# Softmax division after the weighted sum, and quarters of a 3x3 local attention that overlap

## The chip, the cores and the metric

The kernel runs on the 8 cores of one Trainium2 chip. Each core takes 2 of the 16 images and works alone. The metric is the device time of the slowest core in microseconds (us). The kernel before took 649.60 us, the median of three runs (649.56 to 666.09). One profiled execution took 650.21 us; its slowest core has a span of 648.4 us from its first to its last instruction, and all times "at" some microsecond below count from the start of that span.

## The reference

Layer 0 is an attention of every pixel over its own 3x3 neighbourhood, with 8 heads of 8 channels. `_conv` is a convolution, `_bn` a scale and shift per channel, `_unfold` collects the 9 neighbours of a pixel.

```
q = relu(_bn(_conv(x, wq, 0)));  v = _bn(_conv(x, wv, 0))
k = relu(_bn(_conv(x, wk, 1)))                       # 3x3
kp = (_unfold(k, 3, 1) + pos).reshape(B, heads, cph, 9, H, W)
attn = softmax((q.reshape(B, heads, cph, 1, H, W) * kp).sum(axis=2), axis=2)
out = (attn[:, :, None] * unfold_v).sum(axis=3).reshape(B, C, H, W)
x1 = relu(_bn(out))
```

Layer 1 is an attention of all 4096 pixels of an image over each other, with 32 channels:

```
f = theta(x1)^T phi(x1);  y = softmax(f, axis=-1) g(x1)
result = Ww y + bw + x1
```

## The kernel before

**Layout.** The two images of a core lie side by side on the partitions (64 channels each). Layer 0 goes over the 4096 pixels in 8 chunks of 512 and 4 quarters of 1024. An engine takes its instructions in the order in which they are written, and semaphores join the engines, so the order in the code is the order on the chip.

**Layer 0, one quarter u.** TensorE (PE) makes q (`q_piece`, L518), and k and v in pieces (`kv_piece`, L532: 6 pieces for a chunk of k, 1 for one of v). One piece is a pair of matmuls, one for each image, that write different halves of a PSUM bank. ScalarE (ACT) moves k and v out to `kp` and `vp`. VectorE (DVE) forms the 9 products of q with a shifted k plus pos (`prod`, L346), PE sums each over a head's channels (`headsums`, L550) into the logits. Then comes the softmax: maximum `lmax` and difference `lsub` on DVE (L358, L362), exp on ACT, sum `lsum`, reciprocal `lrcp` and division on DVE (L369, L373, L376). `attn` is split into two float16 parts (`attn_hi` on ACT L468, `attn_lo` on DVE L380). For each of 18 steps (9 taps, two halves) PE spreads the weights of a head over its channels (`spread`, L567 and L568, 8 matmuls into one of two PSUM banks), DVE multiplies by the shifted v (`av`, L397), and GpSimd (POOL) adds the 9 taps into `acc` (L508). ACT turns `acc` into x1 (`finish_x1`, L438).

The 18 steps of quarter u carry the products of quarter u+1, one before every second `av`, and on PE pieces of k and v to fill in. The softmax of u+1 starts when all 18 are done. In the last quarter PE adds the 9 taps of the last chunk itself, in a PSUM bank with an identity matrix (`accumulate`, L577).

**Between the layers.** PE projects x1 to theta and phi (`project`, L61) and to g (`project_g`, L69). ACT and DVE split theta and phi in a high and a low part (L76, L84), and 48 copies on SP's DMA queue (`copy_near`, L113) lay the parts out for the first image.

**Layer 1.** There are 16 blocks of 512 queries. For each a "slot" phase finds the row maxima: 32 slots, each a matmul (L810) into one of four PSUM banks and a maximum over 512 columns on DVE (`tmax`, L963). The maxima are negated (`nmax`, L970), transposed on PE (L819) and copied by ACT (L925). Then 32 tiles of scores (L898), exp on ACT (L950), and the weighted sums (L844). The slots of block g+1 run inside block g, `LEAD` = 8 slots ahead; the slots of block 0 and the first 8 of block 1 run ahead of all tiles.

Of the kernel before, what the change touches and what calls it, by code (L numbers as in the profile page):

```python
# [45 lines left out]
G_BANKS = (3, 4, 0, 1)  # L46
# [75 lines left out]
class Both:  # L122


    def __init__(self, nc, ctx):
# [31 lines left out]
        self.near_in = [sem(f"near_in{i}") for i in range(COPY_SEMS)]  # L157
        self.far_in = sem("far_in")
# [23 lines left out]
def layer0_attention(nc, block, x, consts, both):  # L182
# [4 lines left out]
    with ExitStack() as ctx:  # L187
# [3 lines left out]
        def sem(name):  # L191
# [8 lines left out]
        weights_headsum = sb("weights_headsum", [P, (2 * K + 2) * C + 64])  # L200
        weights = weights_headsum[:, 0:(2 * K + 2) * C].rearrange("p (s n) -> p s n", n=C)
        wq, wk, wv = weights[:, 0, :], weights[:, 1:1 + 2 * K, :], weights[:, 1 + 2 * K, :]
        headsum = weights_headsum[:, (2 * K + 2) * C:].rearrange("p (s n) -> p s n", s=2)
# [27 lines left out]
        acc = sb("acc", [P, 2, CH])  # L231
        ps = both.ps
        SPREAD, CONV, QBANK, ACCBANK = 3, 5, 6, 0

# [8 lines left out]
        kv_done = sem("kv_done")  # L243
        kv_free = sem("kv_free")
# [7 lines left out]
        sum_ready = sem("sum_ready")  # L252
        rcp_ready = sem("rcp_ready")
        attn_ready = sem("attn_ready")
# [11 lines left out]
        KV = [("k", 0), ("k", 1), ("k", 2), ("v", 0), ("v", 1), ("k", 3), ("v", 2), ("k", 4), ("v", 3), ("k", 5),  # L266
              ("v", 4), ("k", 6), ("v", 5), ("k", 7), ("v", 6), ("v", 7)]

        def kv_count(kind, c):

            return KV.index((kind, c)) + 1

        LOW_AFTER = (1, 3, 5, 7, 10, 12)

        def spread_bank(n):

            return SPREAD + n % 2 if n < 2 * TAPS * (QUARTERS - 1) else SPREAD - 1 + n % 3

        @block.sync
        def _(sp):  # L280
# [11 lines left out]
            for c in range(X_RING, CHUNKS):  # L292
                sp.wait_ge(kv_done, max(kv_count("k", c - X_RING), kv_count("v", c - X_RING)))
                sp.wait_ge(q_done, c - X_RING + 1)
                load(c)
# [4 lines left out]
        def _(dve):  # L300
# [34 lines left out]
            def products(u, taps):  # L335

                dve.wait_ge(q_ready, 2 * u + 2)
                for t in taps:
                    dy, dx = t // K, t % K
                    n = TAPS * u + t  # L340
                    if dx == 0 and dy != 1:

                        dve.wait_ge(kv_free, kv_count("k", min(2 * u + 1 + (dy == 2), CHUNKS - 1)))
# [9 lines left out]
            for u in range(QUARTERS):  # L353
                if u == 0:
                    products(0, range(TAPS))
# [8 lines left out]
                if u == 0:  # L364
                    dve.wait_ge(sel_in, 16)
# [755 lines left out]
```

## Time and profile before

| stretch of the span (us) | what | PE busy | DVE busy | POOL busy | granted PE clock |
|---|---|---|---|---|---|
| 0 to 51.50 | start, quarter 0 up to its softmax | 36.84 | 24.69 | 5.31 | 0.97 |
| 51.50 to 84.95 | steps of quarter 0, softmax of 1 | 29.55 | 30.82 | 20.39 | 0.99 |
| 84.95 to 120.70 | steps of quarter 1, softmax of 2 | 32.03 | 30.81 | 20.39 | 0.92 |
| 120.70 to 152.20 | steps of quarter 2, softmax of 3 | 27.73 | 29.90 | 20.32 | 0.95 |
| 152.20 to 198.60 | steps of quarter 3, slots of block 0 | 43.16 | 40.41 | 13.68 | 0.83 |
| 198.60 to 224.40 | block 0 | 25.80 | 20.67 | 19.42 | 0.91 |
| 224.40 to 642.50 | blocks 1 to 15 | 415.68 | 311.46 | 335.81 | 1.00 |

The profiled execution took 650.21 us with a span of 648.4 us. Busy time says how long an engine had an instruction running, not that it was at its peak. A granted clock of 1.00 is 2.4 GHz and 0.50 is 1.2 GHz; a value between is a mean over the stretch. Over the whole span PE is busy 94%, DVE 76%, POOL 67% and ACT 50%.

### The profile page before, as it was taken

To read this page: it belongs to the slowest core of one execution; us is meant where nothing else is said; L and a number is where in the kernel's file an instruction comes from. 1 tells how busy PE (TensorE), PEld (TensorE's weight loads), DVE (VectorE), ACT (ScalarE), POOL (GpSimd) and SP (SyncE) were. 2 spreads that over 40 slices of the span, in tenths; PEclk is the share of its full clock that TensorE was granted. 3 is DMA by queue.
4 is the path that set the end of the run, shared out by engine and by line. 5 is a ranking of instruction groups with operands and counts; after the bars stand their busy time and mean duration, and the time that the engine had idled before them with its cause. 6 is when DMAs were issued, how large, how long until landed. Compare 5 with 4: busy or idle time off the path is not lost.

```text
span 648.4 us, 10865 instructions; the slowest of 8 cores (644.4 to 648.4 us)
## 1 busy us (share of the span) xinstructions
PE 612.5 (94%) x4164; PEld 338.6 (52%) x4164; DVE 490.1 (76%) x781; ACT 323.6 (50%) x608; POOL 435.3 (67%) x218
## 2 busy tenths in 40 slices
PE   3899979788999999999999999999999999999996
PEld 1334445356556555555655555555555655555432
DVE  2379988999798777777777777777877777777454
ACT  2131311315105656566665656656666665656763
POOL 3005647395303988989788897978989788897900
PEclk9999979899967999999999999999999999999999
DMA  8231100002482000000000000000000000000000
GB/s 171 47 76 39 40 1 2 2 2 54 106 180 52 1 1 9 10 1 10 1 10 8 2 9 1 10 0 10 9 2 9 0 9 10 1 9 1 10 8 9
DMA packets 6803, 15.04 MB, mean 23 GB/s; under 512 B 1568, under 2 KB 1568, under 8 KB 6560
## 3 DMA queue, kind: packets, MB, share of 16 engines
q1 hardware_dynamic: 6464, 14.05, 9.7%
q8 instruction: 33, 0.54, 0.3%
q10 hardware_dynamic: 288, 0.31, 0.2%
q14 instruction: 18, 0.15, 0.1%
HBM read 5.96 MB, written 2.10 MB: 12 GB/s over the span
## 4 chain that ended last, share of the span: by engine, by line
PE 85%; DVE 9%; issue 2%; ACT 2%; DMA 1%; SPq 0%; DVEq 0%; ACTq 0%
PE ps L844 25%; PE ps L898 21%; PE ps L810 19%; PE ps L532 6%; PE ps L550 2%; PE ps L856 2%; PE ps L567 2%; DVE av L397 2%; DVE tmax L963 2%; DVE prod L346 2%; PE ps L568 2%; DMA xw<-in_x 1%; PE ps L577 1%; PE ps L819 1%; PE ps L865 1%
## 5 line engine op out<-in xcount | busy, mean ns | idle before, releaser
L963 DVE TENSOR_REDUCE tmax<-ps 128x1 f32<-128x512 f32 x512 | 316.2, 683 | 93.0 <-PE ps L810 92.9
L950 ACT ACTIVATE prob<-ps 128x512 f32<-128x512 f32 x512 | 262.0, 616 | 128.7 <-PE ps L898 128.1
L898 PE MATMUL ps<-th,ph 100*128 100x512 f32 x512 | 214.0, 422 | 1.9 <-ACT prob L950 1.6
L810 PE MATMUL ps<-ph,th 96*128 96x512 f32 x512 | 210.1, 418 | 1.6 <-DVE tmax L963 1.2
L844 PE MATMUL ps<-prob,gt 128*32 128x512 f32 x1024 | 167.1, 598 | 0.0
L898 PEld LDWEIGHTS ps<-th,ph 100*128 100x128 f32 x512 | 96.9, 190 | 94.5 <-issue 63.7
L810 PEld LDWEIGHTS ps<-ph,th 96*128 96x128 f32 x512 | 100.6, 197 | 26.5 <-DVE tmax L963 6.9
L774 POOL TENSOR_TENSOR sums_early<-prob 128x1024 f32<-128x1024 f32 x30 | 71.1, 2371 | 61.6 <-DVE sum_last L977 36.6
L777 POOL TENSOR_TENSOR sums_late<-sums_late,prob 128x1024 f32<-128x1024 f32 x45 | 107.5, 2389 | 6.5
L774 POOL TENSOR_TENSOR sums_late<-prob 128x1024 f32<-128x1024 f32 x45 | 106.9, 2374 | 0.1
L777 POOL TENSOR_TENSOR sums_early<-sums_early,prob 128x1024 f32<-128x1024 f32 x30 | 71.6, 2385 | 13.9 <-ACT prob L950 11.6
L844 PEld LDWEIGHTS ps<-prob,gt 128*32 128x32 f32 x1024 | 34.8, 109 | 80.1 <-issue 47.7
L508 POOL TENSOR_TENSOR acc<-acc,av 128x512 f32<-128x512 f32 x49 | 62.4, 1273 | 11.9 <-DVE av L397 5.6
L847 PE MATMUL ps<-sums_early,ones 128*32 128x512 f32 x128 | 60.9, 598 | 0.0
L847 PE MATMUL ps<-sums_late,ones 128*32 128x512 f32 x128 | 60.7, 598 | 0.0
L508 POOL TENSOR_TENSOR acc<-av 128x512 f32<-128x512 f32 x7 | 8.9, 1274 | 76.1 <-DVE av L397 50.1
L532 PE MATMUL ps<-xw,weights_headsum 128*64 128x512 f32 x224 | 59.4, 649 | 0.2
L397 DVE TENSOR_TENSOR av<-ps,vp 128x512 f32<-128x512 f32 x72 | 46.6, 685 | 12.0 <-PE ps L568 11.0
L346 DVE SCALAR_TENSOR_TENSOR prod<-kp,pos,ps 128x1024 f32<-128x1024 f32 x36 | 45.5, 1274 | 4.2 <-PE ps L550 2.5
L567 PE MATMUL ps<-attn_hi,sel 128*128 128x128 f16 x288 | 38.9, 225 | 10.1 <-DVE attn_lo L380 8.5
L567 PEld LDWEIGHTS ps<-attn_hi,sel 128*128 128x128 f16 x288 | 28.0, 100 | 33.6 <-DVE av L397 13.1
L568 PE MATMUL ps<-attn_lo,sel 128*128 128x128 f16 x288 | 38.5, 224 | 0.0
(82 smaller groups left out, 449.7 us busy)
## 6 DMA issues: line engine op xcount, KB each, us to landing
xw<-in_x SPq DMA_DIRECT2D x16, 297.0 KB, 5.8
out_dram<-osb SPq DMA_DIRECT2D x16, 128.0 KB, 2.3
th<-kp SPq DMA_DIRECT2D x16, 64.0 KB, 2.0
ph<-kp SPq DMA_DIRECT2D x16, 64.0 KB, 2.0
th<-kp SPq DMA_DIRECT2D x2, 512.0 KB, 5.5
ph<-kp SPq DMA_DIRECT2D x2, 512.0 KB, 8.6
sel_f<-in_sel SPq DMA_DIRECT2D x1, 512.0 KB, 12.5
th<-xw SPq DMA_DIRECT2D x8, 64.0 KB, 2.0
```

Of the source, the lines that this page charges most:

```text
L397: nc.vector.tensor_tensor(av[:, n % AV_RING, :].rearrange("p (a b) -> p a b", b=W), ps[:, spread_bank(n), :].rearrange("p (a b) -> p a b", ...
L508: nc.gpsimd.tensor_tensor(acc[:, n % 2, :], first_term, av[:, slot, :], ALU.add).then_inc(av_free, 2 if t == 1 else 1)
L532: mm = nc.tensor.matmul(ps[C * i:C * i + C, CONV, :].rearrange("p (a b) -> p a b", b=W), wk[:, s, :] if kind == "k" else wv, xw[:, c % X_R ...
L567: nc.tensor.matmul(out, sel[:, grp, :], attn_hi[:, t, :], start=True, stop=False)
L774: nc.gpsimd.tensor_tensor(sums(d), a, b, ALU.add).then_inc(four_added, 1)
L777: nc.gpsimd.tensor_tensor(sums(d), sums(d), c, ALU.add).then_inc(six_added, 1)
L810: nc.tensor.matmul(ps[:, ring_bank("slot", n), :], th[j][0:KR, q0:q0 + P], ph[j][0:KR, (k // 4) * CH:(k // 4 + 1) * CH], start=True, stop= ...
L844: nc.tensor.matmul(ps[CI * (t % 3):CI * (t % 3) + CI, SUMS, :], gt[:, t, g // CHUNKS * CI:(g // CHUNKS + 1) * CI], prob[:, prob_slot(g, t) ...
L847: nc.tensor.matmul(ps[KR:P, SUMS, :], ones[:], z, start=(s == 0), stop=(s == STEPS - 1)).then_inc(pv_done, 1)
L898: nc.tensor.matmul(ps[:, n % SCORE_BANKS, :], ph[j][0:KR + ROWS, t * P:(t + 1) * P], th[j][0:KR + ROWS, cols], start=True, stop=True).then ...
L950: nc.scalar.activation(prob[:, prob_slot(g, t), :], ps[:, (MT * g + t) % SCORE_BANKS, :], ACT.Exp).then_inc(exp_done, 1)
L963: nc.vector.tensor_reduce(tmax[:, m % 2, k % 4, k // 4:k // 4 + 1], ps[:, ring_bank("slot", n), :], AX_X, ALU.max).then_inc(max_free, 1)
```

## The change

- **Division last.** The softmax weights are no longer divided. `attn` holds the exponentials, and these are split and spread. POOL adds the 9 taps of exponentials in four steps (`sum_of_taps`), DVE takes one reciprocal of 128 columns inside the steps of the quarter (before step `RCP_AT` = 6), PE spreads it in float32 (`spread_inverse`, twice a quarter), ACT copies it to `inv_sum`, and POOL multiplies the finished `acc` by it (`scaled`).
- **Overlapped quarters.** Maximum and difference of quarter u+1 come before step 16 of quarter u (`HOLD`), the products before the steps in `PRODUCT_AT`, and the k pieces follow `FILLS`.
- **q and v side by side.** One `qv_piece` issues the two q matmuls on partitions 0 to 63 and the two v matmuls on 64 to 127; v gets a turn in the two spread banks and no longer shares a bank with k.
- **Shared last sum.** Of the last chunk POOL adds taps 0 to 4 and PE taps 5 to 8; PE then adds POOL's sum (`add_pool_sum`, after slot 3), and DVE multiplies by the inverse (`scale_last`, after slot 0).
- **Fewer early slots.** 4 slots of block 1 instead of 8 run ahead of block 0, the transposition of the maxima comes after 3 of them, and block 0 takes 4 more (`TWO_AFTER`). 24 of the 32 g projections move into the slot phase.
- Five matmuls on zeros run on PE before the first input arrives. The two low far copies get a semaphore of their own and go first.

DVE around the softmax of a quarter, before:

```order
L346 SCALAR_TENSOR_TENSOR prod<-kp,pos,ps 128x1024
L397 TENSOR_TENSOR av<-ps,vp 128x512 x2
L358 TENSOR_REDUCE lmax<-ps 128x64 x2
L362 TENSOR_TENSOR lsub<-ps,lmax 128x9x64 x2
L369 TENSOR_REDUCE lsum<-attn 128x64 x2
L373 RECIPROCAL lrcp<-lsum 128x64 x2
L376 TENSOR_TENSOR attn<-attn,lrcp 128x9x64 x2
L380 SCALAR_TENSOR_TENSOR attn_lo<-attn,attn_hi 128x9x64 x2
```

and now:

```order
L368 SCALAR_TENSOR_TENSOR prod<-kp,pos,ps 128x1024
L413 TENSOR_TENSOR av<-ps,vp 128x512 x3
L378 TENSOR_REDUCE lmax<-ps 128x64 x2
L382 TENSOR_TENSOR lsub<-ps,lmax 128x9x64 x2
L413 TENSOR_TENSOR av<-ps,vp 128x512 x2
L392 SCALAR_TENSOR_TENSOR attn_lo<-attn,attn_hi 128x9x64 x2
```

Sum, reciprocal and division have left this place, and two `av` now stand between the difference and `attn_lo`.

POOL in the last quarter (`acc` is the sum of the taps), before:

```order
L508 TENSOR_TENSOR acc<-acc,av 128x512 x7
L508 TENSOR_TENSOR acc<-av 128x512
L508 TENSOR_TENSOR acc<-acc,av 128x512 x7
L755 UNCONDITIONAL_BRANCH
L758 MEMSET ph 4x4096
```

and now:

```order
L530 TENSOR_TENSOR lsub<-attn 128x512
L533 TENSOR_TENSOR lsub<-lsub 128x256
L536 TENSOR_TENSOR lsub<-lsub 128x128
L539 TENSOR_TENSOR lsum<-lsub,attn 128x128
L554 TENSOR_TENSOR acc<-av 128x512
L554 TENSOR_TENSOR acc<-acc,av 128x512 x7
L558 TENSOR_TENSOR acc<-acc,inv_sum 128x512
L570 TENSOR_TENSOR acc<-av 128x512
L570 TENSOR_TENSOR acc<-acc,av 128x512 x3
L871 UNCONDITIONAL_BRANCH
L874 MEMSET ph 4x4096
```

POOL has gained the four sums ahead of the taps, the multiplication behind them, and four additions of the last chunk.

DVE from the last `av` into the slots of block 0, before:

```order
L397 TENSOR_TENSOR av<-ps,vp 128x512 x5
L958 UNCONDITIONAL_BRANCH
L963 TENSOR_REDUCE tmax<-ps 128x1 x4
L84 SCALAR_TENSOR_TENSOR xw<-ps,consts,kp 128x512
L963 TENSOR_REDUCE tmax<-ps 128x1 x4
L84 SCALAR_TENSOR_TENSOR xw<-ps,consts,kp 128x512
L963 TENSOR_REDUCE tmax<-ps 128x1 x24
L970 TENSOR_REDUCE nmax<-tmax 128x4
```

and now:

```order
L413 TENSOR_TENSOR av<-ps,vp 128x512 x5
L1084 UNCONDITIONAL_BRANCH
L1089 TENSOR_REDUCE tmax<-ps 128x1
L426 TENSOR_TENSOR acc<-ps,inv_sum 128x512
L1089 TENSOR_REDUCE tmax<-ps 128x1 x3
L84 SCALAR_TENSOR_TENSOR xw<-ps,consts,kp 128x512
L1089 TENSOR_REDUCE tmax<-ps 128x1 x4
L84 SCALAR_TENSOR_TENSOR xw<-ps,consts,kp 128x512
L1089 TENSOR_REDUCE tmax<-ps 128x1 x24
L1096 TENSOR_REDUCE nmax<-tmax 128x4
```

The product with the inverse (`acc<-ps,inv_sum`) has moved in behind the first slot.

The core of the diff:

```diff
+        HOLD = 16
+        PRODUCT_AT = (2, 3, 5, 6, 8, 9, 11, 12, 13)
+        FILLS = (0, 1, 0, 1, 1, 0, 1, 1, 0, 1, 0, 1, 1, 0, 0, 0, 0, 0)
...
                 for i in range(2 * TAPS):
-                    if i % 2 == 0 and u + 1 < QUARTERS:
-                        products(u + 1, [i // 2])
+                    if i == RCP_AT:
+                        dve.wait_ge(tree_step, 4 * (u + 1))
+                        nc.vector.reciprocal(lrcp[:], lsum[:]).then_inc(rcp_ready, 1)
+                    if i in PRODUCT_AT and u + 1 < QUARTERS:
+                        products(u + 1, [PRODUCT_AT.index(i)])
+                    if i == HOLD and u + 1 < QUARTERS:
+                        max_and_subtract(u + 1)
...
+        def scale_last(dve):
+            dve.wait_ge(last_acc_mm, 1)
+            dve.wait_ge(inv_ready, 2 * QUARTERS)
+            nc.vector.tensor_tensor(acc[:, 1, :], ps[:, ACCBANK, :], inv_sum[:, 1, :],
+                                    ALU.mult).then_inc(last_scaled, 1)
...
+            def sum_of_taps(u):
+                pool.wait_ge(exp_ready, 2 * u + 2)
+                nc.gpsimd.tensor_tensor(lsub[:, 0:4, :], attn[:, 0:4, :], attn[:, 4:8, :],
+                                        ALU.add).then_inc(tree_step, 1)
...
             for n in range(CHUNKS - 1):
+                if n % 2 == 0:
+                    sum_of_taps(n // 2)
...
+                pool.wait_ge(av_free, TAPS * (n + 1))
+                pool.wait_ge(inv_ready, n + 1)
+                nc.gpsimd.tensor_tensor(acc[:, n % 2, :], acc[:, n % 2, :], inv_sum[:, n % 2, :],
+                                        ALU.mult).then_inc(scaled, 1)
...
+            def qv_piece(c):
...
+                if c >= 4:
+                    free_spread_bank(c // 2 - 2, "v", c % 2)
                 for i in range(2):
+                    q = nc.tensor.matmul(
                         ps[C * i:C * i + C, QBANK + c % 2, :].rearrange("p (a b) -> p a b", b=W),
-                        wq, xw[:, c % X_RING, i, 1:1 + CR, 1:1 + W], start=True, stop=True)
+                        wq, xw[0:C, c % X_RING, i, 1:1 + CR, 1:1 + W], start=True, stop=True)
+                for i in range(2):
+                    v = nc.tensor.matmul(
+                        ps[C * i:C * i + C, v_bank(c), :].rearrange("p (a b) -> p a b", b=W),
+                        wv, xw[C:P, c % X_RING, i, 0:CR, 1:1 + W], start=True, stop=True)
...
+            def add_pool_sum():
+                pe.wait_ge(av_free, TAPS * (CHUNKS - 1) + POOL_TAPS)
+                nc.tensor.matmul(ps[:, ACCBANK, :], both.const["ident"], acc[:, 1, :],
+                                 start=False, stop=True).then_inc(last_acc_mm, 1)
...
                 for i in range(2 * TAPS):
...
                     spread(u, *divmod(i, TAPS))
-                    if i % 2 == 1 and not last:
-                        headsums(u + 1, i // 2)
+                    if i in (8, 11):
+                        spread_inverse(u, int(i == 11))
+                    if i - 1 in PRODUCT_AT and not last:
+                        headsums(u + 1, PRODUCT_AT.index(i - 1))
+                    if u < QUARTERS - 2:
+                        fill(FILLS[i])
+                        if i == 14:
+                            qv_piece(2 * u + 4)
+                        if i == 15:
+                            fill(1)
+                        if i == 17:
+                            fill(1)
+                            qv_piece(2 * u + 5)
+                            fill(2)
...
+        FIRST_LEAD, ROW_AT = 4, 3
+        TWO_AFTER = (3, 9, 15, 21)
```

## Rows read from the trace of the kernel before

**Rows 1.** Timeline of DVE: start, duration in us, operation; attn_lo of each quarter.
```profile
50.02 1.43 DVE L380 SCALAR_TENSOR_TENSOR attn_lo<-attn,attn_hi 128x576 f16<-128x576 f32 x2
...
83.31 1.43 DVE L380 SCALAR_TENSOR_TENSOR attn_lo<-attn,attn_hi 128x576 f16<-128x576 f32 x2
...
119.11 1.43 DVE L380 SCALAR_TENSOR_TENSOR attn_lo<-attn,attn_hi 128x576 f16<-128x576 f32 x2
...
150.70 1.43 DVE L380 SCALAR_TENSOR_TENSOR attn_lo<-attn,attn_hi 128x576 f16<-128x576 f32 x2
```

**Rows 2.** Timeline of the slots: first maxima, negated maxima, their transposition, block 0.
```profile
172.97 2.48 DVE L963 TENSOR_REDUCE tmax<-ps 128x1 f32<-128x512 f32 x4 [2.17 <-PE ps L810]
...
193.89 0.19 DVE L970 TENSOR_REDUCE nmax<-tmax 128x4 f32<-128x32 f32 x1
...
196.82 1.09 PE L819 MATMUL ps<-consts,nmax 128*100 128x128 f32 x4
...
198.59 0.80 PE L898 MATMUL ps<-th,ph 100*128 100x512 f32 x1 [0.25 <-ACT th L925]
```

**Rows 3.** Chain that ended last, pieces by start and duration; steps of quarter 0.
```profile
55.40 0.57 PE ps L550 x16
55.98 1.01 PE ps L532 x4
57.99 0.57 PE ps L550 x16
...
165.98 0.91 PE ps L577 x2
```

**Rows 4.** Timeline of DVE at the softmax of quarter 1.
```profile
76.00 1.41 DVE L358 TENSOR_REDUCE lmax<-ps 128x64 f32<-128x576 f32 x2
77.33 1.41 DVE L362 TENSOR_TENSOR lsub<-ps,lmax 128x576 f32<-128x576 f32 x2
```

**Rows 5.** Timeline of the start: first q and k, second k, first products, first maximum.
```profile
10.48 1.97 PE L518 MATMUL ps<-xw,weights_headsum 128*64 128x512 f32 x4 [10.48 <-DMA xw<-in_x]
...
12.22 7.09 PE L532 MATMUL ps<-xw,weights_headsum 128*64 128x512 f32 x24
...
20.27 5.37 PE L532 MATMUL ps<-xw,weights_headsum 128*64 128x512 f32 x24
...
26.60 4.86 DVE L346 SCALAR_TENSOR_TENSOR prod<-kp,pos,ps 128x1024 f32<-128x1024 f32 x4 [0.34 <-ACT kp L415]
...
42.30 1.42 DVE L358 TENSOR_REDUCE lmax<-ps 128x64 f32<-128x576 f32 x2 [0.77 <-PE ps L550]
```

**Rows 6.** Busy time by stretch: span, PE, PEld, DVE, ACT, POOL (instructions), PE clock, DMA.
```profile
26.00:28.00 2.00, 0.00 (x0) 0.00 (x0) 1.62 (x3) 0.46 (x1) 0.00 (x0) 1.00 0.00 0
...
30.00:32.00 2.00, 2.00 (x16) 0.49 (x16) 1.46 (x2) 0.00 (x0) 0.00 (x0) 0.50 0.03 8
```

**Rows 7.** Timeline of DVE in quarter 2, where PE has little to fill in.
```profile
133.84 1.27 DVE L346 SCALAR_TENSOR_TENSOR prod<-kp,pos,ps 128x1024 f32<-128x1024 f32 x1
135.03 1.28 DVE L397 TENSOR_TENSOR av<-ps,vp 128x512 f32<-128x512 f32 x2
```

**Rows 8.** Timeline of POOL: seven dependent additions of 512 columns, one of 1024.
```profile
155.70 9.77 POOL L508 TENSOR_TENSOR acc<-acc,av 128x512 f32<-128x512 f32 x7
...
204.41 2.40 POOL L774 TENSOR_TENSOR sums_early<-prob 128x1024 f32<-128x1024 f32 x1 [24.96 <-ACT prob L950]
```

**Rows 9.** Timeline of PE: slots with g between at low clock, slot and score in block 0.
```profile
185.54 0.77 PE L810 MATMUL ps<-ph,th 96*128 96x512 f32 x1
...
186.39 0.77 PE L810 MATMUL ps<-ph,th 96*128 96x512 f32 x1
...
204.41 0.40 PE L810 MATMUL ps<-ph,th 96*128 96x512 f32 x1
204.65 0.40 PE L898 MATMUL ps<-th,ph 100*128 100x512 f32 x1
```

**Rows 10.** Timeline of SP's queue: the last of the 48 near copies.
```profile
182.38 0.57 SPq L113 DMA_DIRECT2D ph<-xw  x1
```

More of the change, by code:

```diff
@@ L351, in products, with max_and_subtract @@
                         op0=ALU.add, op1=ALU.mult).then_inc(prod_ready, 1)
-            for u in range(QUARTERS):
-                if u == 0:
-                    products(0, range(TAPS))
+            def max_and_subtract(u):
                 dve.wait_ge(prod_free, TAPS * (u + 1))
@@ L484, in _ @@
                         high_part(nc, act, both, c)
-                    copy_g(nc, act, both, 2)
-                    for c in range(4, 6):
-                        high_part(nc, act, both, c)
+                    high_part(nc, act, both, 4)
+                    copy_inverse(u, 0)
+                    high_part(nc, act, both, 5)
+                    copy_inverse(u, 1)
                     finish_x1(6)
@@ L541, in fill @@
+                                          start=(s == 0), stop=(s == 2 * K - 1))
+                if s == 2 * K - 1:
+                    mm.then_inc(k_done, 1)
+            todo = [(c, s) for c in range(CHUNKS) for s in range(2 * K)]
             def fill(n):
                 for _ in range(n):
-                    kv_piece(*todo.pop(0))
+                    k_piece(*todo.pop(0))
             def headsums(u, t):
@@ L614, in _ @@
                     project(nc, pe, both, 3)
-                    for n in range(16, 24):
+                    for n in range(8):
                         project_g(nc, pe, both, n // 4, n % 4)
-                    pe.wait_ge(both.gt_ready, 2)
+                    pe.wait_ge(av_ready, 2 * TAPS * u)
                 pe.wait_ge(lo_ready, 2 * (u + 1))
@@ L742, in _ @@
             for low, to, rows, source in copies(both, 1):
-                sp.dma_start(to[rows, :].bitcast(F32), (both.low if low else both.high)[source, :].bitcast(F32))\
-                    .then_inc(far_in, 16)
+                if low:
+                    sp.dma_start(to[rows, :].bitcast(F32), both.low[source, :].bitcast(F32))\
+                        .then_inc(both.far_low_in, 16)
+            for low, to, rows, source in copies(both, 1):
+                if not low:
+                    sp.dma_start(to[rows, :].bitcast(F32), both.high[source, :].bitcast(F32)).then_inc(far_in, 16)
             for g in range(BLOCKS):
@@ L937, in _ @@
             high_part(nc, act, both, 7)
-            copy_g(nc, act, both, 3)
+            for k in range(1, 4):
+                copy_g(nc, act, both, k)
             row_of_maxima(0)
@@ L1016, in _ @@
                 reduce_slot(n)
+                if n == SCALE_AFTER_SLOT:
+                    both.scale_last(dve)
                 if n in LOW_AFTER_SLOT:
@@ L1020, in _ @@
             negated_maxima(0)
-            for n in range(SLOTS, SLOTS + LEAD):
+            for n in range(SLOTS, SLOTS + FIRST_LEAD):
                 reduce_slot(n)
```

316 lines of the change are left out of this document (184 added, 132 removed).

## The prediction

> **What bounds the kernel now.** I read the table of stretches first. In blocks 1 to 15 PE is busy throughout and the change does not touch them, so what is decided is decided before block 1. Next I read the timeline of DVE for marks: the first spread of a quarter starts where `attn_lo` ends, at 51.45, 84.74, 120.54 and 152.13 [rows 1], and block 0 starts with its first scores at 198.59 [rows 2]. The quarters thus take 33.29, 35.80 and 31.59 us, and from quarter 2 to block 0 it is 78.05.
>
> The chain of waits shows PE as the bound in the steps of quarters 0 and 1: headsum 0.57, a piece of k 1.01, and a period of 2.59, which leaves 0.50 for each of two spreads [rows 3]. The reader is to see that no wait lies between these pieces. Then the steps end, and the softmax runs from 76.00 to 84.74, 8.74 us in which DVE, ACT and DVE follow each other and PE soon has nothing to do [rows 1, 4].
>
> **The start.** The first q takes 1.97 and the first k 7.09, the second k 5.37 [rows 5]; a piece of the size of q takes 1.01 [rows 3]. The slow first pieces cost 0.96 + 1.72 = 2.68. The matmuls on zeros run ahead of the input, which arrives at 10.48, and should take this slow phase on themselves. But they end before the input is there, and in this trace a pause of 2 us from 26 to 28 was followed by a granted clock of 0.50, which is 1.2 GHz, at 30 to 32 [rows 6]. So the gain lies between 0 and 2.68. I take 1.9, nearer to the upper end because the pause is shorter if the zeros run at low speed. From the first maximum at 42.30 to the first spread it is 9.15 now [rows 5, 1]. Afterwards PE has two q and v tiles and six pieces of k there, 2 x 1.01 + 5.37 = 7.4. The softmax beside it is shorter: maximum and difference 2.75 [rows 4], two passes on ACT, and `attn_lo` 1.43, together some 6. The gain is 1.75.
>
> **Quarters 0 and 1.** PE has 18 spreads of 0.50, 9 headsums of 0.57, 12 pieces of 1.01, two q and v tiles, and two spreads of the inverse. Such a spread is four float32 matmuls of 128 columns, as many columns as one `accumulate`, 0.91 [rows 3]. A q and v tile is bounded by 1.01, if its four matmuls run side by side, and 2.02, if q and v follow each other. I take 1.01: two matmuls of half width take hardly longer than one of full width (1.01 and 0.91 [rows 3]), so the array does work in halves, though the rows show that for columns only. Sum: 9.0 + 5.1 + 12.1 + 2.0 + 1.8 = 30.0. One wait is new. The second v tile needs the bank that the `av` of step 16 frees, and that stands behind maximum and difference: on DVE 0.64 + 2.75 + 0.64 = 4.0 after spread 15, on PE 3.0 of work. Behind it PE's last two pieces and the next quarter queue. So 31.1 each, and 6.9 is gained on 33.29 + 35.80.
>
> DVE has 9 x 1.19 + 18 x 0.64 [rows 7] + 2.75 + 1.43 and a reciprocal, 27.3, and is not the bound here; sum and division cost it nothing any more. ACT's two more copies of the inverse in a quarter lie in its idle time.
>
> Here the Trainium skill speaks against the change: "TensorEngine Tiling (Array Packing)", section "Key Properties", says that a change of the tiling mode drains the engine. The row agrees so far that a lone piece takes 1.01 and one in a run of six 5.37 / 6 = 0.90 [rows 3, 5]. By that rule a new mode for 8 tiles adds, as an estimate, 8 x 0.11 = 0.9 to the sum; without it the sum stays.
>
> **From quarter 2 to block 0.** Here POOL becomes the bound. A dependent addition of 512 columns takes 9.77 / 7 = 1.40, and 1024 columns 2.40 [rows 8]. On the line through both, the four sums of 512, 256, 128 and 128 columns take 3.4. A quarter is then 16 x 1.40 + 2 x 1.40 + 3.4 = 28.6, below 31.1, so POOL keeps pace in quarters 0 and 1 and ends chunk 3 some 0.4 after quarter 2 starts. Quarter 2 is the first without pieces, DVE needs 27.3, and from here POOL never pauses: two times four sums, 6.8; 24 additions and 3 products for chunks 4 to 6, 37.8; four additions of the last chunk, 5.6. With the 0.4 it ends at 50.6. DVE and PE are through with the last step and their own taps at about 27.3 + 19 = 46, and PE stands at `add_pool_sum`, with project 6 and all slots after the fourth behind it; DVE stands at `scale_last` with 31 slots behind it.
>
> Then PE adds, 0.91. DVE took 193.89 - 172.97 = 20.92 for 32 slots and two low parts [rows 2]; a slot less (0.62) and the product more (0.64) leave it at that. From `nmax` to the scores it was 4.70, because eight slots stood there; transposition, copy and start are 198.59 - 196.82 = 1.77 of it [rows 2], so 1.96 with `nmax`. Sum 50.6 + 0.91 + 20.9 + 1.96 = 74.4 against 78.05: 3.65 gained. If the new products and sums on POOL cost less, PE's 46 decides, and up to 4.5 more is gained; if they cost more, all of it is lost first here.
>
> Two losses. PE stands still for some 4 us before `add_pool_sum`, and a low clock may follow as in [rows 6]: the addition then takes 0.91 more, and if it lasts, a slot with a g projection takes 0.85 (185.54 to 186.39 [rows 9]) where DVE needs 0.62, for 20 slots 4.6. I take 0.9, from 0 to 5.5. At full clock the 24 g projections hide behind DVE's 0.62 a slot. Block 0 has 4 slots more, 0.24 each from slot to score [rows 9]: 0.95, from 0 to 4 x 0.62.
>
> SP's near copies now begin some 3.5 later in quarter 3, since ACT reaches the high parts only after x1 of chunk 5, which waits for POOL. The last was issued at 182.38, 30.3 after the quarter's first spread [rows 10]; now some 34, and slot 28 asks for it at about 43. So this costs nothing with 7 us to spare. The same late x1 stops DVE at its first low part for under 2 us, within the wait for POOL.
>
> **Sum.** -1.9 - 1.75 - 6.9 - 3.65 + 0.9 + 0.95 = -12.35 on the profiled execution's 650.21, so 637.9. That execution is 0.6 above the median of 649.60, so I predict **637.3 us**.
>
> **Rivals.** *Slower: POOL is the bound everywhere.* No row shows a multiplication on POOL or an addition over `attn`. There are 16 sums and 7 products. If each took as long as the widest addition, 2.40 and a gap of 0.13, a quarter of POOL would be 22.4 + 6 x 2.53 = 37.6; to the end of the last chunk that makes 3 x 37.6 + 5 x 2.53 + 12 x 1.40 = 142 where the sum above has 2 x 31.1 + 50.6 = 113, and the time would be 666. It decides from (12.3 + 5.0 of slack in two quarters) / 23 = 0.75 us more for each. Against it: same instruction, at most 512 columns. The Trainium skill, "GPSIMD Engine Reference", section "Engine selection", puts elementwise work on VectorE, as GpSimd is about twice as slow; the trace agrees with 1.40 against 0.64 [rows 8, 7]. Chance 0.05.
>
> *Less: q and v follow each other, or the slots stay at low clock.* The first adds 1.01 for 8 tiles, all on PE's way: 645. The second adds 4.6: 642. For it speaks that the slots run at 0.85 already now where the clock is low [rows 9]. Chance 0.25.
>
> *More: no low clock and no bank wait.* The start gains 2.68 and not 1.9, the wait of 1.1 in two quarters and the 0.9 at `add_pool_sum` fall away, and block 0 hides its slots: 637.3 - 0.8 - 2.2 - 0.9 - 0.95 = 632.5. Chance 0.20.
>
> **How the numbers follow.** The forecast has 0.50, with a range of its own from 634.5 to 641. Two per cent, about what a measurement here tells from no change, is 13.0 us, so the line is at 636.6. Below it lie the case "more" and somewhat under half of the forecast: 0.20 + 0.23 = 0.43. Slower by over 2% is most of the first rival, 0.04. Within 2% is the rest, 0.53. The range from 631.5 to 645 holds all but the first rival, the edge of "more" and part of "less".
>
> **What would show it.** Right: PE without a pause in quarters 0 and 1, a period near 31.1, a quarter 2 near 27; POOL busy without a gap from the start of quarter 2 to `add_pool_sum`, which waits for it; DVE idle between slot 0 and `scale_last`. Wrong: a q and v tile of 2 us; a period above 33; PE waiting for `inv_sum` copies or for k; POOL products of 2 us; DVE not idle at `scale_last`, which would mean that POOL is not the bound; a low clock in quarter 2, where PE is busy for only 16 of 27 us.

## The result, and the profile after

The changed kernel takes 643.85 us, the median of four runs (642.99 to 645.50), where the kernel before takes 649.58. The ratio is 0.9917, with a 95% interval of 0.989 to 0.9943. So it is faster by 5.4 to 5.7 us, less than half of the 12.3 that the prediction summed up (637.3), and by less than the 2% that a measurement here tells from no change. Some executions of any of these kernels have the cores of one die at a lower clock throughout and take longer; the times given for kernels here and below are medians without them, while the ratios of four experiments (high parts first, all four edits, six zeros, no zeros) still hold some.

The profiled execution took 644.33 us. Its cores differ by 5 us (columns: span, mean granted clock of PE):

```profile
core 3: 642.5 us, clock 0.971
...
core 5: 637.7 us, clock 0.985
```

The slowest core sets the time, and it is one that lost the clock at the start and again in the slots. The terms of the prediction, on core 3 (all times in us; the differences add up to the 6.5 by which the span of 642.5 is over the 636.05 that the prediction's terms give for it):

| stretch | predicted | measured | difference |
|---|---|---|---|
| to the first product | 24.70 | 25.81 | +1.1 |
| first maximum to first spread | 7.4 | 7.05 | -0.35 |
| quarter 0 | 31.1 | 32.83 | +1.73 |
| quarter 1 | 31.1 | 32.83 | +1.73 |
| quarter 2 to the product that ends the last chunk | 52.4 | 53.1 | +0.7 |
| from there to the negated maxima | 20.9 | 22.38 | +1.5 |
| negated maxima to the first score | 1.96 | 2.07 | +0.1 |
| block 0 and the rest | 450.76 | 450.72 | 0 |

**The end of a quarter.** The timelines of DVE, POOL and PE at the end of quarter 0 (start, duration, operation, number of instructions; in brackets the idle time before and what ended it):

```profile
78.34 2.99 DVE L392 SCALAR_TENSOR_TENSOR attn_lo<-attn,attn_hi 128x576 f16<-128x576 f32 x2
82.05 1.29 DVE L413 TENSOR_TENSOR av<-ps,vp 128x512 f32<-128x512 f32 x2 [0.72 <-PE ps L651]
```

```profile
77.70 3.03 POOL L554 TENSOR_TENSOR acc<-acc,av 128x512 f32<-128x512 f32 x2 [1.99 <-DVE av L413]
80.80 1.67 POOL L558 TENSOR_TENSOR acc<-acc,inv_sum 128x512 f32<-128x512 f32 x1
82.43 1.28 POOL L530 TENSOR_TENSOR lsub<-attn 128x512 f32<-128x512 f32 x1
```

```profile
77.76 0.65 PE L584 MATMUL ps<-xw,weights_headsum 64*64 64x512 f32 x2 [1.07 <-DVE av L413]
77.78 0.65 PE L588 MATMUL ps<-xw,weights_headsum 64*64 64x512 f32 x2
...
78.78 1.94 PE L602 MATMUL ps<-xw,weights_headsum 128*64 128x512 f32 x8
81.39 0.23 PE L650 MATMUL ps<-attn_hi,sel 128*128 128x128 f16 x1 [0.67 <-DVE attn_lo L392]
```

The two `attn_lo` take 2.99 where they took 1.43 [rows 1], and beside them POOL's multiplication takes 1.67 where one with no `attn_lo` beside it takes 1.27. PE's wait of 1.07 for the bank of the second v tile is the one that was forecast, and q and v do run side by side: 77.76 to 78.78 is 1.02 for a tile. The 0.67 in front of the first spread is new: there PE is done and waits for `attn_lo`.

**The spreads.** PE in quarter 1, the first matmul of a spread and the headsum behind it:

```profile
86.17 0.23 PE L650 MATMUL ps<-attn_hi,sel 128*128 128x128 f16 x1
...
86.72 0.65 PE L619 MATMUL ps<-prod,weights_headsum 128*32 128x128 f32 x16
...
88.31 0.23 PE L650 MATMUL ps<-attn_hi,sel 128*128 128x128 f16 x1
...
89.31 0.64 PE L619 MATMUL ps<-prod,weights_headsum 128*32 128x128 f32 x16
```

A spread that stands alone takes 0.55 (86.17 to 86.72), two in a row take 1.00 (88.31 to 89.31), so a group costs 0.10 and each spread in it 0.45. In the kernel before they came in twos [rows 3]; now most stand alone. From start to start of PE's instructions quarter 1 is: spreads 9.5, headsums 5.2, pieces of k 12.15, inverse 2.0, q and v 2.05, and waits of 1.07 (bank), 0.67 (`attn_lo`) and 0.16 (a product): 32.8.

**The start.** PE on core 3 and on core 0:

```profile
1.65 6.08 PE L681 MATMUL ps<-yn 128*128 128x512 f32 x10 [1.65 <-POOL yn L176]
10.41 0.65 PE L584 MATMUL ps<-xw,weights_headsum 64*64 64x512 f32 x2 [2.68 <-DMA xw<-in_x]
...
11.43 7.07 PE L602 MATMUL ps<-xw,weights_headsum 128*64 128x512 f32 x24
```

```profile
10.23 0.65 PE L584 MATMUL ps<-xw,weights_headsum 64*64 64x512 f32 x2 [1.77 <-DMA xw<-in_x]
...
11.26 5.37 PE L602 MATMUL ps<-xw,weights_headsum 128*64 128x512 f32 x24
```

The zeros end at 7.73 on core 3, PE then stands still for 2.68, and the first six pieces take 7.07, as long as before [rows 5]; the granted clock at 12 to 14 us is 0.50 there. On the other seven cores they take 5.37.

**The last chunk and the slots.** POOL's last additions, PE's addition of their sum, DVE's first slot, product and slots:

```profile
162.02 4.09 POOL L570 TENSOR_TENSOR acc<-acc,av 128x512 f32<-128x512 f32 x3
```

```profile
166.16 1.13 PE L674 MATMUL ps<-acc,consts 128*128 128x512 f32 x2
```

```profile
164.53 0.69 DVE L1089 TENSOR_REDUCE tmax<-ps 128x1 f32<-128x512 f32 x1 [2.17 <-PE ps L927]
167.33 0.69 DVE L426 TENSOR_TENSOR acc<-ps,inv_sum 128x512 f32<-128x512 f32 x1 [2.11 <-PE ps L674]
...
180.46 0.69 DVE L1089 TENSOR_REDUCE tmax<-ps 128x1 f32<-128x512 f32 x1 [0.16 <-PE ps L927]
...
189.71 0.19 DVE L1096 TENSOR_REDUCE nmax<-tmax 128x4 f32<-128x32 f32 x1
```

POOL ends at 166.11, which is 51.9 after quarter 2 started (forecast 50.6). PE starts to add its sum 0.05 later, and at full clock: the addition takes 1.13, where 0.91 more for a low clock stood in the forecast. In the slots the clock falls at 175, and DVE then waits 0.16 for each slot, as in [rows 9]: 25.2 from slot 0 to the negated maxima, against 23.46 on the two cores that held the clock.

**The clock in quarter 2.** PE busy, granted clock, DMA share and GB/s on core 3, then on core 4:

```profile
122.00:126.00 4.00, 2.66 (x44) 0.78 0.00 0
126.00:130.00 4.00, 4.00 (x59) 0.80 0.00 0
```

```profile
122.00:126.00 4.00, 3.23 (x52) 1.00 0.00 0
126.00:130.00 4.00, 3.50 (x60) 1.00 0.02 6
```

The prediction named a low clock in quarter 2 as a sign of being wrong, and on five of the eight cores it came. Quarter 2 takes 29.8 there, against 29.28 on the three cores that held the clock, and POOL's sum ends 51.9 after its start in place of 51.3.

### The profile page after: what moved, and what is told of

It reads as the page before. It is cut to its first block, busy times and chain, and to the rows that moved or that the text cites. A ratio compares the mean times of both kernels' runs of the same rounds, so it can differ in the third digit from the quotient of the medians.

```text
span 642.5 us, 11040 instructions; the slowest of 8 cores (637.2 to 642.5 us)
## 1 busy us (share of the span) xinstructions
PE 615.0 (96%) x4230; PEld 346.0 (54%) x4230; DVE 481.8 (75%) x762; ACT 328.2 (51%) x616; POOL 463.5 (72%) x245
## 4 chain that ended last, share of the span: by engine, by line
PE 83%; DVE 9%; issue 2%; POOL 2%; ACT 2%; DMA 1%; SPq 0%; DVEq 0%; POOLq 0%; ACTq 0%
PE ps L961 25%; PE ps L1023 22%; PE ps L927 19%; PE ps L602 6%; PE ps L619 2%; DVE prod L368 2%; PE ps L973 2%; DVE av L413 2%; PE ps L650 2%; DVE tmax L1089 2%; DMA xw<-in_x 1%; PE ps L936 1%; PE ps L651 1%; PE ps L982 1%; PE ps L658 1%
## 5 line engine op out<-in xcount | busy, mean ns | idle before, releaser
L602 PE MATMUL ps<-xw,weights_headsum 128*64 128x512 f32 x192 | 50.2, 639 | 0.0
L650 PE MATMUL ps<-attn_hi,sel 128*128 128x128 f16 x288 | 40.5, 227 | 4.8 <-DVE attn_lo L392 2.6
L651 PE MATMUL ps<-attn_lo,sel 128*128 128x128 f16 x288 | 40.1, 225 | 0.0
L530 POOL TENSOR_TENSOR lsub<-attn 128x512 f32<-128x512 f32 x4 | 5.1, 1270 | 39.0 <-ACT attn L488 39.0
```

Source lines behind the costliest of these rows:

```text
L602: mm = nc.tensor.matmul(ps[C * i:C * i + C, CONV, :].rearrange("p (a b) -> p a b", b=W), wk[:, s, :], xw[:, c % X_RING, i, row:row + CR, c ...
L650: nc.tensor.matmul(out, sel[:, grp, :], attn_hi[:, t, :], start=True, stop=False)
```

## The experiments

Each kernel is the changed one with the edit that is shown. Ratios are to the kernel before, run beside each series; its median went from 649.6 to 650.3 between the series, so a difference of under 1 us between two of these kernels is not read from the times alone.

**GpSimd pauses at `attn_lo`.**

```diff
                     pool.wait_ge(av_ready, TAPS * n + t + 1)
+                    if t == 7 and n in (1, 3, 5):
+                        pool.wait_ge(lo_ready, n + 3)
```

> The changed kernel, but GpSimd holds back the seventh addition of chunks 1, 3 and 5 until both attn_lo of the next quarter are written. In the changed kernel two attn_lo took 2.99 us where GpSimd added beside them (78.34 to 81.33) and 1.43 in the kernel before, where it did not. Theory 'the two engines slow each other': attn_lo is back at 1.43 to 1.5, the additions at 1.27 to 1.40 and the multiplication at 1.3 (from 1.67); quarters 0 and 1 shrink by 0.67 each, the time in which PE waited for attn_lo (32.83 to 32.2), quarter 2 by up to 1.5 (29.76 to 28.3). GpSimd starts its last two additions some 1.5 later and gets 0.8 of that back, so in quarter 3, where it never pauses, it ends later by up to 0.7 against the start of quarter 2 less the 0 to 0.6 of gaps: the total is 0.7 to 1.5 below the changed kernel's 643.85, some 642.7. Rival 'attn_lo is slow for its own reason' (its inputs come late from ACT, or its new place): attn_lo stays near 3.0 and the total rises by up to 1.5.

Measured: 644.36 us, ratio 0.991 (0.9893 to 0.9926), no gain where 642.7 was expected. Core 3, DVE and POOL:

```profile
78.02 1.43 DVE L392 SCALAR_TENSOR_TENSOR attn_lo<-attn,attn_hi 128x576 f16<-128x576 f32 x2
...
146.66 0.75 DVE L84 SCALAR_TENSOR_TENSOR xw<-ps,consts,kp 128x512 fp32r<-128x512 f32 x1 [3.64 <-ACT kp L76]
```

```profile
79.58 2.68 POOL L556 TENSOR_TENSOR acc<-acc,av 128x512 f32<-128x512 f32 x2 [4.20 <-DVE attn_lo L392]
82.34 1.27 POOL L560 TENSOR_TENSOR acc<-acc,inv_sum 128x512 f32<-128x512 f32 x1
...
115.67 1.28 POOL L530 TENSOR_TENSOR lsub<-attn 128x512 f32<-128x512 f32 x1
...
162.05 4.08 POOL L572 TENSOR_TENSOR acc<-acc,av 128x512 f32<-128x512 f32 x3
```

At the end of quarters 0 and 1 both engines are back at their own speed (1.43, and 1.27 for the multiplication), which settles the cause: they slow each other. At the end of quarter 2 POOL is further behind, earlier additions still run beside `attn_lo`, and the two take 2.36. From first spread to first spread quarters 0 and 1 take 32.09 in place of 32.83: the wait of 0.67 is gone. Quarter 2 takes 28.65 in place of 29.85, but here all cores hold the clock, so 0.57 of this is the clock and 0.63 is left for the pause.

So quarter 3 starts 3.0 earlier (141.08 against 144.07 on core 3, where the input also came 0.32 earlier), and nothing of it arrives: slot 0 comes at 164.57, POOL ends at 166.13. DVE stands still for 3.64 at its first low part. That wait leads over ACT's high part and x1 of chunk 5, which stands ahead of it on ACT, to POOL's multiplication. POOL is late because the pause holds it: it stands idle for 4.20 and 3.80 at the end of quarters 0 and 1 (1.99 each in the changed kernel), and begins the sums of quarter 2, from where on it hardly pauses, at 115.67 where it was 115.26. A kernel in which the quarters shrink and POOL is not held was not run.

**High parts ahead of x1, with the pause.**

```diff
-                if u > 0:
+                if u > 0 and not last:
                     finish_x1(2 * u - 1)
...
                         high_part(nc, act, both, c)
+                    finish_x1(2 * u - 1)
                     high_part(nc, act, both, 4)
```

> The kernel with GpSimd's pause at attn_lo, and on ACT the high parts of chunks 0 to 3 ahead of x1 of chunk 5, no longer behind it. With the pause alone quarter 3 began 3.0 us earlier on core 3 (140.94 against 143.93) and slot 0 was reduced at the same time (164.57 against 164.53): VectorE stood idle for 3.64 before its first low part, which waits for ACT's high part, which stands behind x1 of chunk 5, which waits for GpSimd. Theory 'GpSimd reaches VectorE by way of x1': the idle time of 3.64 is gone, slot 0 comes at 20.1 to 20.6 after the start of quarter 3, some 2.5 to 3 earlier than with the pause alone; but GpSimd's last sum still ends at 166.1 on such a core, PE waits 2 to 3 for it, and the total stays at 643.9 to 644.4. Rival 'VectorE and PE alone set the end, GpSimd's last sum has room': the product moves with slot 0, and the total is 641.5. Second rival 'the idle time has another cause': it stays at 3 to 4 us, and so does slot 0.

Measured: 645.8 us, ratio 0.9971 (0.9943 to 1.0). Core 0, DVE and POOL:

```profile
161.99 0.69 DVE L1092 TENSOR_REDUCE tmax<-ps 128x1 f32<-128x512 f32 x1 [1.65 <-PE ps L930]
168.52 0.69 DVE L426 TENSOR_TENSOR acc<-ps,inv_sum 128x512 f32<-128x512 f32 x1 [5.84 <-PE ps L677]
```

```profile
162.27 4.09 POOL L573 TENSOR_TENSOR acc<-acc,av 128x512 f32<-128x512 f32 x3
```

The first theory holds as to the place: the wait of 3.64 is gone, slot 0 comes 20.85 after `attn_lo` (23.6 with the pause alone on core 3), and all of it is lost in front of the product, where DVE now stands for 5.84, since POOL's sum ends at 166.36. With the pause POOL is the bound from quarter 2 on. But the time was expected at 643.9 to 644.4 and is 1.4 above that. One part shows on cores 0 and 1, where the clock falls while PE waits for POOL, and its addition takes twice as long:

```profile
166.41 2.07 PE L677 MATMUL ps<-acc,consts 128*128 128x512 f32 x2 [2.88 <-POOL acc L573]
```

This is the loss of 0.9 that the prediction feared at `add_pool_sum`: the granted clock is 0.50 from 166 to 168, and the product comes 27.4 after `attn_lo`, where it is 26.4 on four other cores, and with the pause alone on five. What the rest of the 1.4 is stays open.

**Three taps of the last chunk on GpSimd.**

```diff
-        POOL_TAPS = 5
+        POOL_TAPS = 3
```

> The changed kernel with three taps of the last chunk summed on GpSimd and six on PE, in place of five and four. GpSimd has two additions of 1.40 less and ends 2.7 earlier; PE has two more of 0.93. Theory of the trace of the changed kernel 'at this place GpSimd and PE are nearly even' (PE waited 0.25 us for GpSimd's sum): the product moves by -0.25 to +0.3, and the total stays at 643.6 to 644.2. The prediction's theory 'GpSimd alone is the bound by 4 us': the product comes 2.5 earlier, and the total is 641.5.

Measured: 645.6 us, ratio 0.9925 (0.9908 to 0.9942); by the ratios no difference to the changed kernel can be told. POOL's sum ends 2.3 ahead of slot 0 and no longer 1.6 behind it, yet the product comes 24.15 after `attn_lo` of quarter 3 in place of 23.4, later than the 0.3 that was expected at most: PE's two more additions delay slot 0 by 1.1. The prediction's own theory, POOL as the bound by 4 us, would have brought the product 2.5 earlier. At this place POOL and PE with DVE were nearly even; with the other kernels' gains missing, relief for POOL alone is worth nothing.

**Slots 0 to 3 ahead of the product.**

```diff
-        SCALE_AFTER_SLOT = 0
+        SCALE_AFTER_SLOT = 3
```

> The changed kernel, but VectorE reduces slots 0 to 3 before the product that ends the last chunk, and not slot 0 alone. In the changed kernel it stood idle for 2.11 us before that product, with PE's slots 1 to 3 ready at 164.9 to 165.7 and GpSimd's sum at 166.1. Theory 'GpSimd's last sum bounds this place, and VectorE's 20.9 us of slots behind it are a chain': three reductions (1.88) go into the idle time, the product starts at the same time or up to 0.3 later, and the negated maxima come 1.6 to 1.9 earlier: total 642.1. Rival 'what comes behind is not VectorE's chain' (the near copies of the last chunk, or x1 of it): the reductions wait for PE later instead, and the total stays at 643.9.

Measured: 642.1 us, ratio 0.9884 (0.9862 to 0.9907). Core 3:

```profile
159.78 2.48 DVE L1089 TENSOR_REDUCE tmax<-ps 128x1 f32<-128x512 f32 x4 [2.18 <-PE ps L927]
162.59 0.69 DVE L426 TENSOR_TENSOR acc<-ps,inv_sum 128x512 f32<-128x512 f32 x1 [0.32 <-PE ps L674]
164.16 0.75 DVE L84 SCALAR_TENSOR_TENSOR xw<-ps,consts,kp 128x512 fp32r<-128x512 f32 x1 [0.89 <-ACT kp L76]
```

The idle time of 2.11 before the product shrinks to 0.32, as expected, but 0.89 of it comes back at the next low part, which waits for ACT's high part of chunk 6. From slot 0 to the negated maxima it is 22.64 on the cores at full clock, 0.82 less than 23.46. The time fell by more than that, 1.75. Five of the eight cores held the clock here and two did in the changed kernel, which may be the rest; that the edit caused this is not shown.

**All four edits, and the same without the pause.** The first has the edits of the four kernels above, the second lacks the two lines of the pause.

> The kernel with the pause and the high parts first, and GpSimd relieved at its end: three taps of the last chunk there and six on PE, and slots 0 to 3 reduced before the product. Theory 'GpSimd, from quarter 2 on never idle, is what ate the time that the quarters gave': with two additions (2.8) taken from it its sum ends at 163.4 on a core like core 3 of the changed kernel; slot 0 comes 21.2 to 21.7 after quarter 3's start, at 162.2, the product at 164.8 to 165.2 in place of 167.33, and three of the slots behind it are done, worth 0.8 as measured: 2.9 to 3.3 below the changed kernel, total 640.7. Rival 'what is gained ahead of the slots is lost in them' (near copies, low clock): the interval from slot 0 to the negated maxima grows above 25 us on most cores, and the total stays above 643.

Measured: 641.1 us (640.7 expected), ratio 0.988 (0.9846 to 0.9915). Slot 0 comes 21.9 after `attn_lo`, the product 24.4 after it (163.11 on core 3, POOL's sum ends at 161.13), and the interval from slot 0 to the negated maxima is 22.29 to 22.33 on all eight cores.

> The kernel with all four edits but without GpSimd's pause at attn_lo: high parts first, three taps on GpSimd, slots 0 to 3 ahead of the product. Theory 'the slowing of attn_lo costs its own time as soon as GpSimd is not the bound behind it': quarters 0, 1 and 2 are back at 33.07, 32.83 and 29.2 to 29.8 in place of 31.5 to 31.9, 32.10 and 29.36, quarter 3 to the product stays at 24.4, and the total is 1.9 to 2.6 above all four edits: 643.3. Rival 'what the pause gives is lost behind it, as when it stood alone': the total is that of all four edits, 641.2.

Measured: 644.3 us (two executions, no ratio). The quarters are back at 32.83, 32.83 and 29.85. The time is 3.1 above all four edits, but not all of that is the pause: in the profile three cores, the slowest three, lost the clock at the start (first six pieces 7.07 in place of 5.37), and with all four edits none did. From the first spread of quarter 0 to the negated maxima it is 138.6 to 138.8 on core 3 and on the three slowest, against 136.9 to 137.0 on all eight cores with the pause. So the pause, worth nothing alone, is worth some 1.8 us, 0.57 of it by the clock in quarter 2, as soon as POOL is relieved behind it and x1 is out of DVE's way. That it stops short of the 2.7 by which the quarters shrink is seen in quarter 3: up to the product it takes 24.4 with the pause and 23.45 to 23.6 without.

**Matmuls between the slots.**

```diff
                     max_slot(4 * c + i)
+                    if c >= 2:
+                        if c == 2 and i == 0:
+                            pe.wait_ge(low_ready, CHUNKS - 1)
+                        nc.tensor.matmul(ps[:, SUMS, 0:256], th[0][0:KR, i * P:(i + 1) * P],
+                                         ph[0][0:KR, 0:256], start=True, stop=True)
```

> The changed kernel with one more matmul of 256 columns on PE in each of slots 8 to 31 of block 0's maxima (its result is overwritten unread). In the changed kernel six of eight cores fell to a granted clock of 0.50 in this stretch, where PE has pauses between the slots, and VectorE then waited 0.16 for each: 25.0 us from slot 0 to the negated maxima against 23.46 on two cores. Theory 'PE's pauses bring the low clock': more cores hold 1.00, the interval is 23.5 on most, block 0 starts without low clock, total 0.5 to 1.5 lower, 642.9. Rival 'the clock falls whatever PE does here': as many cores fall, a slot at low clock then takes 0.97 in place of 0.85, the interval is 27 and the total 646.

Measured: 642.4 us, ratio 0.9883 (0.9863 to 0.9902). Core 1, stretches of the slots (PE busy, granted clock, DMA share, GB/s), the changed kernel first:

```profile
172.00:176.00 4.00, 3.33 (x16) 0.80 0.44 108
176.00:180.00 4.00, 4.00 (x16) 0.50 0.92 206
```

```profile
172.00:176.00 4.00, 3.44 (x23) 1.00 0.46 113
176.00:180.00 4.00, 4.00 (x29) 1.00 0.96 216
```

On all eight cores the interval is 23.13 to 23.48 now, against two of eight; the work that PE does for nothing costs nothing, since DVE sets the pace. The clock still falls behind 186, where PE waits for the first row of maxima.

**The start: six matmuls on zeros, and none.**

```diff
-            for _ in range(5):
+            for _ in range(6):
```

> The changed kernel with six matmuls on zeros ahead of the input in place of five, 1.22 us more. On core 3 of the changed kernel the zeros ended at 7.73, PE stood still for 2.68 until the input was there, the granted clock fell to 0.50 at 12 to 14 us and the first six pieces of k took 7.07; on the other cores the pause was 0 to 2.10, no fall, and the pieces took 5.37. Theory 'the pause decides': no core has a pause above 1.5, none has a low clock before 20 us, all have 5.37; a core that had the long pause gains 1.7, a core without a pause starts its first q up to 1.2 later. The slowest core sets the time, so the total falls by 0 to 1.5, some 643.2. Rival 'the granted clock at the start is chance': some core still shows 7.07 after a pause of 1.5 or less, and the total stays at 643.9.

Measured: 644.2 us, ratio 0.9934 (0.9905 to 0.9962). Core 2:

```profile
1.65 7.24 PE L681 MATMUL ps<-yn 128*128 128x512 f32 x12 [1.65 <-POOL yn L176]
10.84 0.65 PE L584 MATMUL ps<-xw,weights_headsum 64*64 64x512 f32 x2 [1.94 <-DMA xw<-in_x]
...
11.86 7.07 PE L602 MATMUL ps<-xw,weights_headsum 128*64 128x512 f32 x24
```

Three cores lost the clock, after pauses of 2.27, 1.94 and 1.91. The input came later on them, so the pause was no shorter. In another kernel a core kept 5.37 after a pause of 2.83, so pauses of 1.9 to 2.8 end both ways. No core with a shorter pause lost the clock in any profile. The expectation that no core would lose it missed; chance is part of it.

In the second kernel the loop with its matmul is removed.

> The changed kernel without the matmuls on zeros ahead of the input, as in the kernel before. Theory 'the zeros take the slow phase on themselves': the first product comes 16.1 us after the first q on every core (as in the kernel before, 10.48 to 26.60), against 13.70 on most cores of the changed kernel and 15.40 on those that lost the clock in the pause; the total rises by 0.7 to 2.4, some 645.6. Rival 'the first matmuls are slow for want of data or weights, not of clock': 13.7 on most cores, and the total stays at 643.9.

Measured: 645.7 us, ratio 0.9953 (0.9922 to 0.9984). The first product comes 15.26 to 16.22 after the first q on the eight cores, against 13.70 on seven cores of the changed kernel. The zeros are worth some 2 us, and the rival of late data or weights is out. What makes the first matmuls slow is not seen in the clock's row: without zeros the granted clock reads 1.00 from 10 to 16 us, while a first q matmul takes 1.12 in place of 0.65.

**Maximum and difference one step later, with the pause.**

```diff
-        HOLD = 16
+        HOLD = 17
```

> The kernel with GpSimd's pause, and maximum and difference of the next quarter one step later, behind the multiplication of step 16, which frees the bank of the second v tile. Theory of the prediction 'the wait for this bank, 1.07 on PE, is on the path of quarters 0 and 1': the wait is gone, and a quarter takes 1.0 less than with the pause alone, 31.0 in quarter 1 in place of 32.10. Rival 'the softmax then ends the quarter': attn_lo ends 0.6 later against step 15, PE waits for it in place of the bank, and quarter 1 takes 31.9 to 32.3.

Measured, one execution: 647.09 us. PE has no wait for the bank any more, and waits for `attn_lo` instead (core 3):

```profile
80.17 0.23 PE L652 MATMUL ps<-attn_hi,sel 128*128 128x128 f16 x1 [1.85 <-DVE attn_lo L392]
```

Quarter 1 takes 32.90 on six cores (34.4 on two), where the pause alone gives 32.10: worse than the rival said. Bank and softmax pull at the same step, and what the one gains the other loses.

**Everything, and PE kept busy up to block 0.** All four edits, the matmuls between the slots (256 columns in slots 8 to 23, 512 in 24 to 31), and six more around the transposition of the maxima:

```diff
+            def keep_busy(i, n):
+                nc.tensor.matmul(ps[:, SUMS, 0:n], th[0][0:KR, i * P:(i + 1) * P], ph[0][0:KR, 0:n],
+                                 start=True, stop=True)
...
                 if n == SLOTS + ROW_AT:
+                    keep_busy(0, CH)
+                    keep_busy(1, CH)
                     max_row(0)
                 max_slot(n)
+            for i in range(4):
+                keep_busy(i, CH)
```

> The kernel with all four edits, and more matmuls on PE whose result is overwritten unread: one of 256 columns in each of slots 8 to 23, one of 512 in slots 24 to 31, where no g projection stands, two ahead of the transposition of the maxima and four ahead of block 0's first score. With all four edits every core held 1.00 until 180 and had 0.50 from there to 190, and the first nine scores of block 0 came 0.85 apart where VectorE needs 0.62. Theory 'PE's pauses bring the low clock': the clock stays at 1.00 through 180 to 192, the scores come 0.62 apart, 1 to 2 us are gained on the 641.2 of that kernel: 639.7. Rival 'the first scores wait for something else': the clock is held and the time stays at 641.2. Second rival 'these matmuls stand in the way of the first row and score': the interval from the negated maxima to the first exponential grows above 2.91, and the time is 641.5 to 642.5.

Measured: 639.1 us (three executions), ratio 0.9829 (0.9814 to 0.9844), the fastest of all and 4.8 below the changed kernel. Core 3, all four edits first, then this kernel:

```profile
184.00:186.00 2.00, 1.75 (x5) 0.50 1.12 238
186.00:188.00 2.00, 2.00 (x6) 0.50 0.70 147
```

```profile
184.00:186.00 2.00, 2.00 (x10) 1.00 1.14 246
186.00:188.00 2.00, 2.00 (x9) 1.00 0.20 45
```

```profile
184.70 7.87 DVE L1104 TENSOR_REDUCE tmax<-ps 128x1 f32<-128x512 f32 x13 [0.26 <-PE ps L930]
```

Block 0 starts at full clock, and 13 slots of DVE in it take 7.87, 0.61 each and without a gap, as the first theory said. The first exponential comes 2.54 after the negated maxima in place of 2.91.

## Why the prediction was right in part and wrong in size

- **Start: the size right by luck, on the wrong core.** The zeros were put at 1.9, between two bounds. Without them the median is 1.9 higher, but no core gains 1.9: from first q to first product seven cores gain 2.4 on the 16.12 of the kernel before, and core 3, which lost the clock in the pause, gains 0.7. What was not weighed is that the slowest core counts: in seven of the ten profiles with five zeros at least one of the eight had lost the clock. The way from first maximum to first spread was 7.05 for 7.4, PE's work as forecast.
- **Quarters 0 and 1: the step that failed, 31.1 each against 32.83.** Pieces, headsums, q and v side by side and the bank wait came as summed. Three terms were too small. *First* `attn_lo` was entered at 1.43 from [rows 1], where POOL was not adding beside it, and PE's wait for it at nothing. The overlap put POOL's last two additions and its product there, and the pause shows that this costs 0.74 a quarter, and 0.63 in quarter 2. The Trainium skill, "SBUF — State Buffer", section "Who interferes with whom", has the rule that speaks against this part of the change: a VectorE instruction with two inputs in SBUF contends with a GpSimd instruction that reads SBUF. The trace agrees: beside POOL's additions two `attn_lo`, which read `attn` and `attn_hi` from SBUF, became 1.56 longer, while two `av`, with one input in PSUM, took 1.28 beside POOL (at 91.53) and 1.29 with POOL idle (at 49.22). *Second* a spread was entered at 0.50, half of a pair; standing alone it takes 0.55, which adds 0.5 a quarter. *Third* the inverse took 2.0 for 1.8. The remaining 0.3 lies in headsums, pieces and a wait of 0.16 for a product.
- **The drain by a change of tiling mode: not on top of the 1.01.** The prediction weighed 0.9 for 8 tiles by the rule of the Trainium skill, "TensorEngine Tiling (Array Packing)", section "Key Properties", and left it out of the sum; a tile took 1.02 to 1.03, hardly more than the 1.01 of a lone piece. What was left out is the 0.10 for each group of spreads between other shapes.
- **Quarter 2 to block 0: POOL's end nearly right, the slack beside it wrong.** POOL did set the end, at 51.9 for 50.6, of which 0.57 is the low clock in quarter 2. It began quarter 2's sums 1.1 after the quarter's start and not 0.4, and it did pause, for 0.29, 0.52 and 0.57 in quarter 2. (By the prediction's own line the four sums make 3.6 and not 3.4; they took 3.1.) But PE and DVE were not through at 46: slot 0 was reduced at 50.3. Quarter 2 took 29.85 for the 27.3 of DVE's work, with `attn_lo` slow, the clock low and PE waiting 1.21 for `attn_lo`; and quarter 3 up to slot 0 took 20.5 for 19, a figure for which the prediction has no row. So POOL was the bound by 1.6 and not by over 4, and three taps on POOL in place of five moved the product later and not earlier. DVE's wait at its first low part was 0.48 here, within the forecast of under 2; with the quarters made faster and POOL held it grew to 3.64, ahead of the slots and not in place of the wait for POOL. The 0.9 for a low clock at `add_pool_sum` did not come, which hides half of POOL's lateness in the sum.
- **The slots: the rival "less" in part.** It had the slots at low clock with 4.6, on top of 637.3, and 642 in all. Six cores of eight fell, the slowest among them, for 1.5 to 1.8. Keeping PE busy shows the size of it: 1.5 us.
- **Block 0: the size right.** 4 slots more, 0.95 forecast and 0.9 measured from the first score to the end. That it is the slots alone is not shown: block 0's first scores also ran at low clock, before and after.

By rows and experiments the 6.5 on core 3 are, roughly: `attn_lo` beside POOL some 1.5 in quarters 0 and 1; the spreads and the inverse 1.5; the low clock 1.1 at the start and 1.5 in the slots; and the end of layer 0 0.7, where POOL and the clock in quarter 2 cost 1.3 and the forecast low clock at the addition was spared.

## What to carry to other kernels

When work moves beside other work, price it in its new place: ask for each pair of VectorE and GpSimd instructions that will now run together whether the one has both inputs in SBUF and the other reads SBUF, since a duration from the old trace may no longer hold there. A gain that is bought by holding back the engine behind it is lost at that engine until it is relieved, and the same edit that gave nothing alone gave some 1.8 us afterwards; so try edits in pairs with the bound behind them. Before a difference of two times is put down to an edit, compare the same stretch on all cores: of the 3.1 between two kernels here, the rest was a clock lost at the start. With eight cores and the slowest counting, sum the terms with the unlucky clock in them, and where PE has pauses beside another engine's pace, matmuls for nothing can pay.

## What was not expected of the hardware

`attn_lo` and POOL's additions do not just share: both are held up, two `attn_lo` 2.99 for 1.43 and POOL's multiplication 1.67 for 1.27. The clock at the start was lost on some cores after pauses of 1.91 to 3.05 us and kept on others after pauses of up to 2.83. In the slots it fell on six cores of eight where PE's only pauses are those between slots. The Trainium skill, "TensorE: Matmul & The Clock Gate", section "A second HAM failure mode: psum-queue depth-cycling", tells for another kernel of such falls from short pauses between groups of matmuls. Two kernels here agree, as the clock stayed at 1.00 in the slots when their pauses were filled (matmuls between the slots, and everything with PE kept busy). Four float32 matmuls of 64 rows, 64 columns and 512 moving columns run side by side in 1.02 us.
